# Layer-0 aggregation with node tiles summed in PSUM banks that a register names

## The chip, the cores and the metric

The kernel runs on one NeuronCore of one Trainium2 chip. The metric is the device time of one execution in microseconds, the median of the runs. The engines are TensorE (PE; PEld is its weight load), VectorE (DVE), ScalarE (ACT), GpSimd (POOL) and SyncE (SP, which here only starts DMAs).

## What is computed

Two layers of a graph network over 3125 nodes with 256 features and 50000 edges; each layer is a graph attention branch plus a linear attention branch, then a mixture of experts. The part touched here is the sum of the first layer's attention messages over each node's incoming edges, 8 heads of 32:

```
x = x + _L0_gnn_ref(xn, ..., edge_index) + _L0_mix_ref(xn[None], ...)[0]
x = x + _L0_ffn_ref(_layernorm(x, axis=-1)[None], ...)[0]
...
alpha = softmax over the edges of one dst
out = segment_sum(h[src] * alpha, dst, num_segments=N)
```

The kernel divides by the sum of the weights afterwards: every head carries a 33rd column of ones, so a row has 8 x 33 = 264 columns (`ROW0`).

## The kernel before

All is fp32 unless said. The edges are sorted by destination and cut into blocks of 256 (`EB`, `SUB` = 2 halves of 128). The 3125 nodes make 25 tiles of 128 (`NT`). A *window* is one block paired with one node tile. There are 196 blocks and 24 tile borders, so 220 windows (`W`); windows of one tile stand next to each other, and a tile of the first nodes has many windows, one of the last nodes few. `K.window` holds the tile number of each window, made in the stage `items` (function `items_project_l0`) by VectorE step by step.

The program is a chain of stages with a barrier between them. The stage of the change is `sum0` (function `aggregate_l0`). For each window w:

- SP loads 256 rows of 264 numbers from `edge_h0` into `rows[w % 10]` (264 KB), once PE has finished window w - 10.
- Messages: the rows are multiplied by the weights `al`, half by VectorE (`message`, L1716), half by GpSimd (L1690).
- One-hots: a 128 x 128 matrix for each half that tells which edge goes to which node of the tile. For four windows of five ScalarE makes it by an absolute distance (L1659) and a ReLU (L1667), for the fifth VectorE (L1722).
- PE multiplies one-hot and messages, two matmuls that accumulate in one of four PSUM banks (L1707). In the trace a fp32 matmul is two records, so a window is four records.
- VectorE adds the bank to `acc[:, window, :]` in SBUF (`add`, L1730). It reads the tile number from `K.window` into a register of its sequencer first (L1727) and PE may reuse the bank after that (`s_acc`).

Messages run four windows ahead of additions on VectorE. Each engine's loop body is 20 windows long (`J`) and runs 11 times. A read of a register from SBUF is a load, then register arithmetic for a range check and an assert; the trace calls them TENSOR_LOAD, FUSED_REGOPS and SEQ_ASSERT, on the engine's sequencer (DVEq, PEldq). The score stage before it (`edge_scores_l0`) has such a read on PE for every window (L991).

Of the kernel before, what the change touches and what calls it, by code (L numbers as in the profile page):

```python
# [20 lines left out]
I32 = mybir.dt.int32  # L21
FP8 = mybir.dt.float8e4
ALU = mybir.AluOpType
ACT = mybir.ActivationFunctionType
AX = mybir.AxisListType.X

P = 128
# [3 lines left out]
NT = -(-N // P)  # L31
# [3 lines left out]
EB = 256  # L35
NB = -(-E // EB)
W = NB + NT - 1
SUB = EB // P
# [18 lines left out]
ROW0 = H0 * (DH0 + 1)  # L57
# [2 lines left out]
FIRST = {H1: 16, 1: 0}  # L60
EARLY = {H1: 56, 1: 58}
KQ = 5
EARLY0 = 26
HELD_AT = 5120
PEN_AT = {H0: 9900, H1: 10300, 1: 3100}
# [73 lines left out]
def aligned(engine, first, last):  # L139

    return engine.bass.Fori(first, last, engines=[engine.engine], head_slot={engine.engine: 0})


class Steps:
# [54 lines left out]
def items_project_l0(prog, K, A):  # L199


    with Stage(prog, "items") as st:
# [5 lines left out]
        R = DH0 + 1  # L208
# [15 lines left out]
        passed = K.arena_a[:, 0:W * (NT - 1)].rearrange("p (w t) -> p w t", w=W)  # L224
        passed_c = st.sbuf("passed_c", [WP, WC, NT - 1])
        t_f = st.sbuf("t_f", [P, W])
        t_c = st.sbuf("t_c", [WP, WC])
        t_first = st.sbuf("t_first", [WP, WC])
        b_col = st.sbuf("b_col", [WP, WC, 3], I32)
# [156 lines left out]
        def _(dve):  # L386
            n = [0]

            def step(ins):
                n[0] += 1  # L390
                ins.then_inc(s_dve, 1)
                dve.wait_ge(s_dve, n[0])
# [46 lines left out]
            dve.tensor_scalar(clip[:, :, :], rel[:, :, :], -1.0, float(P), ALU.max, ALU.min).then_inc(s_key, 1)  # L439
            step(dve.tensor_reduce(t_f[:, :], passed[:, :, :], AX, ALU.add))  # L440
            step(dve.tensor_copy(K.window[:, :], t_f[:, :]))
            dve.wait_ge(s_key, 1)
            dve.wait_ge(s_rows, 32)
            dve.tensor_tensor(last[:, :, :], key[:, :, :], key_next[:, :, :], ALU.not_equal).then_inc(s_srcf, 1)
# [1174 lines left out]
def aggregate_l0(prog, K):  # L1619

    H, acc = H0, K.acc0
    R = DH0 + 1
    with Stage(prog, "sum0") as st:
        Q, U2, J = 10, 4, 20
        AHEAD = 4
        al = K.al[:, 0:WS * H].rearrange("p (s h) -> p s h", h=H)
        rows = K.xn[:, :, :].rearrange("p t d -> p (t d)")[:, 0:Q * SUB * ROW0].rearrange("p (q s r) -> p q s r", q=Q, s=SUB)
        by_dve = [j for j in range(J) if j % 5 == 4]  # L1630
        by_act = [j for j in range(J) if j not in by_dve]
        made = {j: n for n, j in enumerate(by_act)}
        hot = st.sbuf("hot", [P, Q, SUB, P])
        away = st.sbuf("away", [P, 2, SUB, P])
        one = st.sbuf("one", [P, 1])
        ps = st.psum("ps", [P, U2, 512])
        s_zero = st.sem("zero")
        s_rows = [st.sem(f"rows{q}") for q in range(Q)]
        s_one, s_away, s_hot, s_hot2, s_msg0, s_msg1, s_sum, s_acc = (st.sem(n) for n in ("one", "away", "hot", "hot2", "msg0", "msg1", "sum", "acc"))
        turns = W // J  # L1640
        block = st.block()

        @block.sync
        def _(sp):
            with aligned(sp, 0, turns) as i:
                for j in range(J):
                    w, q = i * J + j, j % Q
                    sp.wait_ge(s_sum, w + 1)
                    sp.dma_start(rows[:, q, :, :], K.edge_h0[bass.ds(w * EB, EB), :].rearrange("(s p) r -> p s r", p=P)).then_inc(s_rows[q], 16)

        @block.scalar
        def _(act):
            NA = len(by_act)

            def distance(i, n):
                w, d = i * J + by_act[n], i * NA + n
                act.wait_ge(s_hot, d + 1)
                for s in range(SUB):
                    ins = act.activation(away[:, n % 2, s, :], K.iota_row[:, :], ACT.Abs, bias=K.rel_col[:, bass.ds(w * SUB + s, 1)], scale=-1.0)  # L1659
                ins.then_inc(s_away, 1)  # L1660

            def one_hot(i, n):
                j = by_act[n]
                w, d = i * J + j, i * NA + n
                act.wait_ge(s_sum, w + 1)
                act.wait_ge(s_away, d + 1)
                act.activation(hot[:, j % Q, :, :], away[:, n % 2, :, :], ACT.Relu, bias=one[:, 0:1], scale=-1.0).then_inc(s_hot, 1)  # L1667

            act.sem_inc(s_hot, 2)
            act.wait_ge(s_one, 1)  # L1670
            distance(0, 0)
            with aligned(act, 0, turns - 1) as i:
                for n in range(NA):
                    distance(i + (n + 1) // NA, (n + 1) % NA)
                    one_hot(i, n)
            for n in range(NA):
                if n + 1 < NA:
                    distance(turns - 1, n + 1)
                one_hot(turns - 1, n)

        @block.gpsimd
        def _(pool):
            st.clear_stale(pool)
            with aligned(pool, 0, turns) as i:
                for j in range(J):
                    w, q = i * J + j, j % Q
                    pool.wait_ge(s_rows[q], 16 * (i * (J // Q) + j // Q + 1))
                    pool.nop(nofuse=True)
                    view = rows[:, q, 1, :].rearrange("p (h r) -> p h r", h=H)
                    pool.tensor_tensor(view, view, al[:, bass.ds(w * SUB + 1, 1), :].rearrange("p s h -> p (s h)").unsqueeze(2).broadcast_to([P, H, R]),  # L1690
                                       ALU.mult).then_inc(s_msg1, 1)

        @block.tensor
        def _(pe):
            pe.sem_inc(s_sum, Q)
            with aligned(pe, 0, turns) as i:
                for j in range(J):
                    w, q, u = i * J + j, j % Q, j % U2
                    if j in made:
                        pe.wait_ge(s_hot, i * len(by_act) + made[j] + 3)  # L1700
                    else:
                        pe.wait_ge(s_hot2, i * len(by_dve) + by_dve.index(j) + 1)
                    pe.wait_ge(s_msg0, w + 1)
                    pe.wait_ge(s_msg1, w + 1)
                    pe.wait_ge(s_acc, w + 1)
                    for s in range(SUB):
                        ins = pe.matmul(ps[:, u, 0:ROW0], lhsT=hot[:, q, s, :], rhs=rows[:, q, s, :], start=(s == 0), stop=(s == SUB - 1))  # L1707
                    ins.then_inc(s_sum, 1)

        @block.vector  # L1710
        def _(dve):
            def message(i, j):
                w, q = i * J + j, j % Q
                dve.wait_ge(s_rows[q], 16 * (i * (J // Q) + j // Q + 1))
                view = rows[:, q, 0, :].rearrange("p (h r) -> p h r", h=H)
                dve.tensor_tensor(view, view, al[:, bass.ds(w * SUB, 1), :].rearrange("p s h -> p (s h)").unsqueeze(2).broadcast_to([P, H, R]),  # L1716
                                  ALU.mult).then_inc(s_msg0, 1)

            def one_hot(i, j):
                w = i * J + j  # L1720
                dve.wait_ge(s_sum, w + 1)
                dve.tensor_tensor(hot[:, j % Q, :, :], K.rel_col[:, bass.ds(w * SUB, SUB)].unsqueeze(2).broadcast_to([P, SUB, P]),  # L1722
                                  K.iota_row[:, :].unsqueeze(1).broadcast_to([P, SUB, P]), ALU.is_equal).then_inc(s_hot2, 1)

            def add(i, j):
                w, u = i * J + j, j % U2
                window = dve.value_load(K.window[0:1, bass.ds(w, 1)], min_val=0, max_val=NT - 1)  # L1727
                dve.wait_ge(s_sum, w + 1 + Q)
                dve.wait_ge(s_acc, w + U2)
                dve.tensor_tensor(acc[:, window, :], acc[:, window, :], ps[:, u, 0:ROW0], ALU.add).then_inc(s_acc, 1)  # L1730

            dve.sem_inc(s_acc, U2)
            dve.memset(one[:, :], 1.0).then_inc(s_one, 1)
            dve.memset(acc, 0.0).then_inc(s_zero, 1)
            dve.wait_ge(s_zero, 1)
            for j in range(AHEAD):
                message(0, j)
            with aligned(dve, 0, turns - 1) as i:
                for j in range(J):
                    message(i + (j + AHEAD) // J, (j + AHEAD) % J)  # L1740
                    if (j + AHEAD) % J in by_dve:
                        one_hot(i + (j + AHEAD) // J, (j + AHEAD) % J)
                    add(i, j)
            for j in range(J):
                if j + AHEAD < J:
                    message(turns - 1, j + AHEAD)
                    if j + AHEAD in by_dve:
                        one_hot(turns - 1, j + AHEAD)
                add(turns - 1, j)
            dve.wait_ge(s_acc, W + U2)  # L1750


def first_best(dve, step, logits, bias, code, EX, tmp, best, hot, pick):
# [1110 lines left out]
def build(nc, A, out):  # L2864
    with ExitStack() as stack:
# [14 lines left out]
        K.last_col = prog.sbuf("last_col", [P, WS])  # L2880
        K.hi_col = prog.sbuf("hi_col", [P, WS], BF16)
        K.window = prog.sbuf("window", [P, W], I32)

        K.src_s = prog.dram("src_s", [NB, EB], I32)
        K.dst_s = prog.dram("dst_s", [NB, EB], I32)
# [91 lines left out]
```

## Time and profile before

| | us |
|---|---|
| median of 3 runs | 3234.79 |
| lowest and highest run | 3234.34, 3239.66 |
| span of the profiled execution | 3241.8 |
| busy in the span: PE, DVE, POOL, ACT | 2228.9, 2056.2, 1722.4, 1246.0 |

The profiled execution is one of its own and comes with its span only, 7.0 us above the median. Busy times are sums over the whole span; matmul ends are modelled, so that PE's records overlap. The engines' sequencers, which wait, branch and do register arithmetic, are not counted as busy.

### The profile page before, as it was taken

Reading aid. Unit: us, or ns where it says so; the run is one execution under the profiler, and the core shown is the slowest. Engines: PE = TensorE matmul, PEld = TensorE weight load, DVE = VectorE, ACT = ScalarE, POOL = GpSimd, SP = SyncE. Lnnn points to the kernel's source line nnn. Section 1 sums busy time; section 2 is a strip of 40 time slices with the busy share of each in tenths; the row PEclk is TensorE's granted clock in tenths of the full one; section 3 lists DMA queues with packets and bytes.
Section 4 is the critical chain, followed back from the end, with each engine's and each line's share of the span. In section 5 each row is a group of like instructions: output and inputs, shape, how many; then the busy total and the mean of one; then the engine's idle time right before and its main releaser. Section 6 shows DMA issues by size and latency. Waiting matters only on the chain. (4 is left out here: it accounts for less than half of the span.)

```text
span 3241.8 us, 48906 instructions
## 1 busy us (share of the span) xinstructions
PE 2228.9 (69%) x10992; PEld 1503.4 (46%) x10993; DVE 2056.2 (63%) x3849; ACT 1246.0 (38%) x3616; POOL 1722.4 (53%) x1802
## 2 busy tenths in 40 slices
PE   3635777767997389948673899997661766654693
PEld 2322333335555356535562677776551444433341
DVE  7587777778788343452677788887682666665221
ACT  2223333326775221234001666665201666652010
POOL 1586777733554301132554777774466777751213
PEclk9867787778999599979766999998765899885555
DMA  4768888874885278825996788886896555530454
GB/s 140 205 181 231 260 263 262 261 235 138 218 219 161 96 254 278 263 90 197 364 396 196 243 274 269 273 276 166 240 291 175 148 147 149 146 107 23 132 152 132
DMA packets 456713, 668.49 MB, mean 206 GB/s; under 512 B 67154, under 2 KB 334092, under 8 KB 456001
## 3 DMA queue, kind: packets, MB, share of 16 engines
q1 hardware_dynamic: 334017, 357.96, 36.3%
q0 software_dynamic: 87248, 261.86, 27.3%
q10 hardware_dynamic: 35296, 46.90, 4.1%
q8 instruction: 64, 1.05, 0.1%
q14 instruction: 88, 0.72, 0.1%
HBM read 491.69 MB, written 176.23 MB: 206 GB/s over the span
## 5 line engine op out<-in xcount | busy, mean ns | idle before, releaser
L1533 POOL DMA_INDIRECT xn<-table,src_col x572 | 595.8, 1042 | 180.6 <-issue 148.9
L1574 PE MATMUL sum_h_ps<-xn,sum_h_hot 128*128 128x261 f32 (+1 forms) x1936 | 526.5, 415 | 192.0 <-DVE xn L1588 128.8
L1574 PEld LDWEIGHTS sum_h_ps<-xn,sum_h_hot 128*128 128x128 f32 x1936 | 369.7, 201 | 341.3 <-DVE xn L1588 251.6
L1092 POOL DMA_INDIRECT arena_a<-table,src_col x264 | 265.6, 1006 | 267.7 <-issue 184.7
L978 POOL DMA_INDIRECT arena_b<-table,src_col x336 | 318.7, 949 | 111.7 <-issue 108.6
L1588 DVE TENSOR_TENSOR xn<-xn,al 128x514 f32<-128x514 f32 (+1 forms) x352 | 243.4, 692 | 167.9 <-DMA xn<-table,src_col 164.0
L1597 DVE TENSOR_TENSOR arena_a<-arena_a,sum_h_ps 128x522 f32 (+1 forms) x440 | 246.1, 559 | 62.1 <-issue 38.2
L1707 PE MATMUL sum_ps<-xn,sum_hot 128*128 128x264 f32 x880 | 245.4, 406 | 31.4 <-DVE arena_a L1730 10.4
L1690 POOL TENSOR_TENSOR xn<-xn,al 128x264 f32<-128x264 f32 x220 | 158.8, 723 | 168.5 <-DMA xn<-edge_h 165.5
L1009 ACT ACTIVATE xn<-score_ps_en 128x512 f32<-128x512 f32 x220 | 131.4, 597 | 291.1 <-PE score_ps_en L995 287.4
L999 PE MATMUL score_ps_hd<-arena_a,score_hot 128*128 x1320 | 238.8, 330 | 0.0
L1707 PEld LDWEIGHTS sum_ps<-xn,sum_hot 128*128 128x128 f32 x880 | 151.9, 191 | 124.6 <-issue 88.1
L995 PE MATMUL score_ps_en<-enc_rows,score_attr 30*128 30x256 bf16 x440 | 101.2, 317 | 130.8 <-DVE xn L1037 85.7
L1040 DVE TENSOR_REDUCE al<-xn 128x528 f32 (+1 forms) x220 | 154.7, 703 | 32.8 <-DVE xn L1037 32.0
L999 PEld LDWEIGHTS score_ps_hd<-arena_a,score_hot 128*128 128x128 bf16 x1320 | 129.1, 112 | 91.4 <-issue 61.3
L756 POOL DMA_INDIRECT xn<-table,src_col x104 | 124.9, 1201 | 84.8 <-issue 84.8
L1574 PE MATMUL sum_h_ps<-arena_b,sum_h_hot 128*128 128x261 f32 x704 | 166.8, 383 | 0.9 <-DVE arena_b L1588 0.6
L1559 ACT ACTIVATE xn<-xn,al 128x129 f32<-128x129 f32 x528 | 167.2, 388 | 0.0
L1555 ACT ACTIVATE xn<-al 128x4 f32<-128x4 f32 (+1 forms) x352 | 71.2, 203 | 238.3 <-DMA xn<-table,src_col 237.4
L1037 DVE TENSOR_TENSOR xn<-xn,score_ps_hd 128x528 f32<-128x528 f32 x220 | 153.4, 697 | 14.2 <-PE score_ps_hd L999 13.2
L1540 ACT ACTIVATE sum_h_away<-iota_row,rel_col 128x128 f32<-128x128 f32 x440 | 149.2, 386 | 11.1 <-DVE sum_h_one L1600 11.1
L2053 POOL DMA_DIRECT2D y_slots<-al x32 | 28.4, 888 | 220.0 <-DVE al L2029 219.9
(516 smaller groups left out, 4628.7 us busy)
## 6 DMA issues: line engine op xcount, KB each, us to landing
xn<-edge_h SPq DMA_DIRECT2D x220, 264.0 KB, 3.2
edge_h<-arena_b SPq DMA_DIRECT2D x84, 528.0 KB
arena_b<-kept SPq DMA_DIRECT2D x66, 516.0 KB, 5.4
xn_t<-edge_rows SPq DMA_DIRECT2D x110, 256.0 KB, 4.6
score_h_hot<-hots SPq DMA_DIRECT2D x220, 128.0 KB, 11.7
kept<-arena_a ACTq DMA_DIRECT2D x40, 516.0 KB, 9.1
xn<-kept SPq DMA_DIRECT2D x66, 257.0 KB
arena_a<-in_f_w SPq DMA_DIRECT2D x16, 1024.0 KB, 8.7
```

Of the source, the lines that this page charges most:

```text
L978: pool.indirect_dma_start(rows[:, q, k, :], None, K.table0[:, :], bass.IndirectOffsetOnAxis(ap=K.src_col[:, g * GS + k:g * GS + k + 1], ax ...
L999: ins = pe.matmul(ps_hd[:, m, s, 0:D + H], lhsT=hot[:, q, edges[s]], rhs=near[:, window, c, :], start=(c == 0), stop=(c == 2))
L1037: dve.tensor_tensor(prod[:, m, :].rearrange("p (s d) -> p s d", s=SUB), enc[:, m, :].rearrange("p (s d) -> p s d", s=SUB), ps_hd[:, m, :, ...
L1040: dve.tensor_reduce(al[:, bass.ds(w * SUB, SUB), :], prod[:, m, :].rearrange("p (s h r) -> p s h r", s=SUB, h=H), AX, ALU.add).then_inc(s_ ...
L1092: pool.indirect_dma_start(rows[:, q, s, :], None, table, bass.IndirectOffsetOnAxis(ap=K.src_col[:, w * SUB + s:w * SUB + s + 1], axis=0)). ...
L1533: pool.indirect_dma_start(rows[w][:, s, 0:RW], None, table, bass.IndirectOffsetOnAxis(ap=K.src_col[:, w * SUB + s:w * SUB + s + 1], axis=0 ...
L1559: ins = act.activation(cols, cols, ACT.Copy, scale=al[:, w * SUB + 1, h:h + 1])
L1574: ins = pe.matmul(ps[:, u, b, 0:part], lhsT=hot[:, w % QH, s, :], rhs=rows[w][:, s, b * part:(b + 1) * part], start=(s == 0), stop=(s == S ...
L1588: dve.tensor_tensor(view, view, al[:, bass.ds(w * SUB, HALF), :].rearrange("p s h -> p (s h)").unsqueeze(2).broadcast_to([P, HALF * H, RW ...
L1597: dve.tensor_tensor(out, out, ps[:, j % U2, :, 0:part], ALU.add).then_inc(s_acc, 1)
L1690: pool.tensor_tensor(view, view, al[:, bass.ds(w * SUB + 1, 1), :].rearrange("p s h -> p (s h)").unsqueeze(2).broadcast_to([P, H, R]), ALU ...
L1707: ins = pe.matmul(ps[:, u, 0:ROW0], lhsT=hot[:, q, s, :], rhs=rows[:, q, s, :], start=(s == 0), stop=(s == SUB - 1))
```

## The change

In `items` VectorE makes two more tables: `K.bank` with, for each window, tile number + 1 and tile number modulo 8, and `K.tile_end` with the number of windows up to each tile's end. In `sum0` the additions in SBUF are gone. PE first writes zeros into all eight banks; a window's two matmuls then accumulate (`start=False`) into bank (tile modulo 8), which a register names. The registers are read four windows at a time by `load_four` (its rows in the profile are those of L147). PE waits until `s_free` has reached the tile number + 1. ScalarE waits for each tile's last window, copies the bank to `acc` and writes zeros to it for the tile 8 further on. VectorE makes both one-hots by two comparisons with a column (L1700) and the whole message in one product (L1704). GpSimd does nothing in the stage.

```
+def load_four(engine, values, low, high):
+    return engine.bass.values_load_multi_w_load_instructions(values, engines=(engine.engine,), min_val=low, max_val=high)[1]
...
             step(dve.tensor_copy(K.window[:, :], t_f[:, :]))
+            step(dve.tensor_scalar(K.bank[:, 0, :], K.window[:, :], 1, None, ALU.add))
+            step(dve.tensor_scalar(K.bank[:, 1, :], K.window[:, :], BANKS - 1, None, ALU.bitwise_and))
+            step(dve.tensor_copy(key_i[:, :], key_t[:, :]))
+            step(dve.tensor_scalar(K.tile_end[:, 0:NT - 1], key_i[:, :], EB.bit_length() - 1, None, ALU.logical_shift_right))
+            step(dve.memset(K.tile_end[:, NT - 1:NT], W))
             dve.wait_ge(s_key, 1)
             dve.wait_ge(s_rows, 32)
...
         @block.scalar
-            distance(0, 0)
...
+            act.wait_ge(s_none, 1)
+            for t in range(NT):
+                end = act.value_load(K.tile_end[0:1, t:t + 1], min_val=1, max_val=W)
+                act.wait_ge(s_sum, end + Q)
+                act.activation(acc[:, t, :], ps[:, t % BANKS, 0:ROW0], ACT.Copy).then_inc(s_out, 1)
+                act.wait_ge(s_out, t + 1)
+                if t + BANKS < NT:
+                    act.activation(ps[:, t % BANKS, 0:ROW0], none[:, :], ACT.Copy).then_inc(s_free, 1)
...
         @block.tensor
             pe.sem_inc(s_sum, Q)
+            pe.wait_ge(s_none, 1)
+            for u in range(BANKS):
+                ins = pe.matmul(ps[:, u, 0:ROW0], lhsT=K.ident[:, :], rhs=none[:, :], start=True, stop=True)
+            ins.then_inc(s_free, BANKS)
             with aligned(pe, 0, turns) as i:
                 for j in range(J):
+                    if j % 4 == 0:
+                        needs = load_four(pe, K.bank[0:1, 0, bass.ds(w, 4)], 1, NT)
+                        banks = load_four(pe, K.bank[0:1, 1, bass.ds(w, 4)], 0, BANKS - 1)
+                    pe.wait_ge(s_hot, w + 1)
+                    pe.wait_ge(s_msg, w + 1)
+                    pe.wait_ge(s_free, needs[j % 4])
                     for s in range(SUB):
-                        ins = pe.matmul(ps[:, u, 0:ROW0], lhsT=hot[:, q, s, :], rhs=rows[:, q, s, :], start=(s == 0), stop=(s == SUB - 1))
+                        ins = pe.matmul(ps[:, bass.ds(banks[j % 4], 1), 0:ROW0].rearrange("p a c -> p (a c)"), lhsT=hot[:, q, s, :], rhs=rows[:, q, s, :],
+                                        start=False, stop=(s == SUB - 1), skip_group_check=True)
                     ins.then_inc(s_sum, 1)
...
         @block.vector
             def message(i, j):
+                dve.wait_ge(s_sum, w + 1)
+                for s in range(SUB):
+                    ins = dve.tensor_scalar(hot[:, q, s, :], K.iota_row[:, :], K.rel_col[:, bass.ds(w * SUB + s, 1)], None, ALU.is_equal)
+                ins.then_inc(s_hot, 1)
                 dve.wait_ge(s_rows[q], 16 * (i * (J // Q) + j // Q + 1))
+                view = rows[:, q, :, :].rearrange("p s (h r) -> p s h r", h=H)
+                dve.tensor_tensor(view, view, al[:, bass.ds(w * SUB, SUB), :].unsqueeze(3).broadcast_to([P, SUB, H, R]), ALU.mult).then_inc(s_msg, 1)
...
-            def add(i, j):
-                w, u = i * J + j, j % U2
-                window = dve.value_load(K.window[0:1, bass.ds(w, 1)], min_val=0, max_val=NT - 1)
-                dve.wait_ge(s_sum, w + 1 + Q)
-                dve.wait_ge(s_acc, w + U2)
-                dve.tensor_tensor(acc[:, window, :], acc[:, window, :], ps[:, u, 0:ROW0], ALU.add).then_inc(s_acc, 1)
```

PE's queue in the loop of `sum0`, before: one window after the loop's start, then the next. ISA and REGISTER_ALU are register instructions; brackets show the semaphores waited for.

```order
L1696 ISA
L1703 ISA [waits sum0_hot]
L1707 MATMUL sum_ps<-xn,sum_hot 128x264 [waits sum0_acc,sum0_msg1,sum0_msg0]
L1707 MATMUL sum_ps<-xn,sum_hot 128x264
L1700 REGISTER_ALU
L1703 REGISTER_ALU [waits sum0_hot]
```

PE's queue at the same place with the change, from the loop's start to the second window of a group of four:

```order
L1680 ISA
L147 TENSOR_LOAD bank
L147 ISA x9
L147 TENSOR_LOAD bank
L147 ISA x8
L1686 REGISTER_ALU
L1690 ISA [waits sum0_free,sum0_msg,sum0_hot]
L1690 MATMUL sum_ps<-xn,sum_hot 128x264 x2
L1686 REGISTER_ALU
```

Two loads of four numbers and 17 register instructions now stand ahead of every fourth window; each number has an arithmetic and an assert instruction of its own (8 of each per group, and an address between the loads).

VectorE's queue, before: a message, then the read of a window's number and its addition, then the next message.

```order
L1716 TENSOR_TENSOR xn<-xn,al 128x264
L1727 ISA
L1727 TENSOR_LOAD window
L1727 ISA x2
L1728 REGISTER_ALU
L1730 ISA [waits sum0_acc,sum0_sum]
L1730 TENSOR_TENSOR arena_a<-arena_a,sum_ps 128x264
L1716 ISA [waits sum0_rows6]
```

VectorE's queue with the change, one whole window:

```order
L1698 REGISTER_ALU
L1700 ISA [waits sum0_sum]
L1700 TENSOR_SCALAR sum_hot<-iota_row,rel_col 128x128
L1700 ISA
L1700 TENSOR_SCALAR sum_hot<-iota_row,rel_col 128x128
L1704 ISA [waits sum0_rows1]
L1704 TENSOR_TENSOR xn<-xn,al 128x528
```

Load and addition have left VectorE; what waits for PE there is now the first comparison, for a window ten back.

## Rows read from the trace of the kernel before

**Rows 1.** The page's head.
```profile
span 3241.8 us, 48906 instructions
```

**Rows 2.** Windows: stretch, length, busy us (count) of PE, PEld, DVE, ACT, POOL, clock, DMA, GB/s.
```profile
780.00:1020.00 240.00, 218.01 (x774) 131.01 (x775) 190.81 (x425) 176.58 (x474) 140.95 (x195) 1.00 0.82 218
1020.00:1040.00 20.00, 16.88 (x72) 12.63 (x70) 17.15 (x44) 6.85 (x18) 8.30 (x14) 1.00 0.47 137
```

**Rows 3.** Groups of instructions of the stage: busy us, mean ns, idle before.
```profile
L1707 PE MATMUL sum_ps<-xn,sum_hot 128*128 128x264 f32 x880 | 245.4, 406 | 31.4 <-DVE arena_a L1730 10.4 <-DVE xn L1716 8.8 <-POOL xn L1690 6.1
...
L1716 DVE TENSOR_TENSOR xn<-xn,al 128x264 f32<-128x264 f32 x220 | 118.7, 540 | 3.3 <-issue 2.4 <-DMA xn<-edge_h 0.8
L1730 DVE TENSOR_TENSOR arena_a<-arena_a,sum_ps 128x264 f32 x219 | 93.6, 427 | 50.0 <-issue 45.4 <-PE sum_ps L1707 1.6 <-DVE arena_a L1730 1.1
```

**Rows 4.** Waits in the stage: us in total, times, longest.
```profile
POOL xn L1690 <- DMA xn<-edge_h: 165.5, 186, 63.1
...
DVE arena_a L1730 <- issue: 45.4, 123, 0.5
...
PE sum_ps L1707 <- DVE arena_a L1730: 10.4, 32, 0.8
```

**Rows 5.** Timeline of DVE in the stage: start us, us.
```profile
900.26 0.43 DVE L1730 TENSOR_TENSOR arena_a<-arena_a,sum_ps 128x264 f32 x1 [0.39 <-issue]
900.61 0.43 DVE L1716 TENSOR_TENSOR xn<-xn,al 128x264 f32<-128x264 f32 x1
901.43 0.43 DVE L1730 TENSOR_TENSOR arena_a<-arena_a,sum_ps 128x264 f32 x1 [0.39 <-issue]
```

**Rows 6.** DVE's sequencer, line L1727: ns min/median/max, first and last start.
```profile
L1727 DVEq FUSED_REGOPS  x420: 46/190/206, 771.8 to 1038.0; - x140
L1727 DVEq TENSOR_LOAD <-window x220: 297/303/333, 771.9 to 1037.7; - x110
```

**Rows 7.** PE's sequencer in the score stage, L991: one read (561.15 to 562), then all.
```profile
L991 PEldq FUSED_REGOPS  x2: 42/96/151, 561.2 to 561.6; - x2
L991 PEldq TENSOR_LOAD <-window x1: 302/302/302, 561.3 to 561.3; - x1
L991 PEldq SEQ_ASSERT  x1: 18/18/18, 561.9 to 561.9; - x1
...
L991 PEldq TENSOR_LOAD <-window x220: 297/307/1542, 271.9 to 684.2; - x110
```

**Rows 8.** PE's sequencer in the stage: loop entry, loop edge, wait.
```profile
L1696 PEldq FUSED_REGOPS  x11: 50/50/50, 762.1 to 1016.6; - x11
...
L1696 PEldq COMPARE_BRANCH  x10: 207/208/221, 792.5 to 1016.4; - x10
...
L1705 PEldq EVENT_SEMAPHORE  x220: 51/51/2332, 766.6 to 1035.8; - x110
```

**Rows 9.** PE's drain in the first mixture of experts, and that stretch's windows row.
```profile
L2004 PEldq DRAIN  x8: 4075/4075/4075, 1168.2 to 1387.3; - x8
...
1168.20:1172.28 4.08, 4.03 (x19) 2.91 (x17) 1.00 0.24 86
```

**Rows 10.** Timeline at the stage's end, PE and DVE.
```profile
1031.61 5.58 PE L1707 MATMUL sum_ps<-xn,sum_hot 128*128 128x264 f32 x24 [0.24 <-POOL xn L1690]
...
1038.51 0.43 DVE L1730 TENSOR_TENSOR arena_a<-arena_a,sum_ps 128x264 f32 x1 [0.40 <-DVE arena_a L1730]
```

**Rows 11.** Timeline of DVE in earlier stages: products, comparisons with a column.
```profile
60.80 0.62 DVE L433 TENSOR_SCALAR xn<-xn,items_t_first 110x256 f32<-110x256 f32 x2
...
135.22 3.14 DVE L847 TENSOR_TENSOR arena_a<-arena_a,mix_gain 128x512 f32<-128x512 f32 x5
```

**Rows 12.** Timeline of PE at the stage's start.
```profile
769.20 1.25 PE L1707 MATMUL sum_ps<-xn,sum_hot 128*128 128x264 f32 x2 [8.76 <-DVE xn L1716]
```

**Rows 13.** ACT's copies from PSUM in the next stage, line L1861.
```profile
L1861 ACT ACTIVATE xn_t<-route_ps_x x25: 358/383/383, 1050.3 to 1081.8; 128x256 f32<-128x256 f32 x25
```

**Rows 14.** Timeline of DVE in `items`, where the new tables are made.
```profile
70.38 0.69 DVE L444 TENSOR_TENSOR xn<-xn 110x512 f32<-110x512 f32 x1 [0.84 <-DMA xn<-key_flat]
```

More of the change, by code:

```diff
@@ L62 @@
 KQ = 5
+BANKS = 8
 EARLY0 = 26
@@ L226, in items_project_l0 @@
         t_f = st.sbuf("t_f", [P, W])
+        key_i = st.sbuf("key_i", [P, NT - 1], I32)
         t_c = st.sbuf("t_c", [WP, WC])
@@ L1625, in aggregate_l0 @@
     with Stage(prog, "sum0") as st:
-        Q, U2, J = 10, 4, 20
-        AHEAD = 4
+        Q, J = 10, 20
         al = K.al[:, 0:WS * H].rearrange("p (s h) -> p s h", h=H)
         rows = K.xn[:, :, :].rearrange("p t d -> p (t d)")[:, 0:Q * SUB * ROW0].rearrange("p (q s r) -> p q s r", q=Q, s=SUB)
-        by_dve = [j for j in range(J) if j % 5 == 4]
-        by_act = [j for j in range(J) if j not in by_dve]
-        made = {j: n for n, j in enumerate(by_act)}
         hot = st.sbuf("hot", [P, Q, SUB, P])
[L1634 to L1637, printed above, removed]
+        none = st.sbuf("none", [P, ROW0])
+        ps = st.psum("ps", [P, BANKS, 512])
+        s_none = st.sem("none")
         s_rows = [st.sem(f"rows{q}") for q in range(Q)]
-        s_one, s_away, s_hot, s_hot2, s_msg0, s_msg1, s_sum, s_acc = (st.sem(n) for n in ("one", "away", "hot", "hot2", "msg0", "msg1", "sum", "acc"))
+        s_hot, s_msg, s_sum, s_free, s_out = (st.sem(n) for n in ("hot", "msg", "sum", "free", "out"))
         turns = W // J
@@ L1652, in _ @@
         def _(act):
[L1653 to L1670, printed above, removed]
-            distance(0, 0)
[L1672 to L1679, printed above, removed]
+            act.wait_ge(s_none, 1)
[6 more added lines that the diff above has]
+                    act.activation(ps[:, t % BANKS, 0:ROW0], none[:, :], ACT.Copy).then_inc(s_free, 1)
         @block.gpsimd
@@ L1683, in _ @@
             st.clear_stale(pool)
[L1684 to L1691, printed above, removed]
         @block.tensor
@@ L1732, in _ @@
[L1732 to L1738, printed above, removed]
-                for j in range(J):
[L1740 to L1750, printed above, removed]
+                view = rows[:, q, :, :].rearrange("p s (h r) -> p s h r", h=H)
+                dve.tensor_tensor(view, view, al[:, bass.ds(w * SUB, SUB), :].unsqueeze(3).broadcast_to([P, SUB, H, R]),
+                                  ALU.mult).then_inc(s_msg, 1)
@@ L1753, in first_best @@
+            dve.memset(none[:, :], 0.0).then_inc(s_none, 1)
+            with aligned(dve, 0, turns) as i:
+                for j in range(J):
+                    message(i, j)
 def first_best(dve, step, logits, bias, code, EX, tmp, best, hot, pick):
@@ L2882, in build @@
         K.window = prog.sbuf("window", [P, W], I32)
+        K.bank = prog.sbuf("bank", [P, 2, W], I32)
+        K.tile_end = prog.sbuf("tile_end", [P, NT], I32)
         K.src_s = prog.dram("src_s", [NB, EB], I32)
```

17 lines of the change are left out of this document (1 added, 16 removed).

## Prediction

> **What bounds the kernel now.** I read the windows first. The stage `sum0` runs from about 761 to 1039 us of a span of 3241.8 us [rows 1]. From 780 to 1020 us no engine is full: PE shows 218 of 240 us, but its ends are modelled; VectorE 191, ScalarE 177, GpSimd 141, DMA 0.82 [rows 2]. So the limit is a chain, not an engine's own work. PE first: at the stage's end 24 matmul records, six windows, take 5.58 us with nothing in the way [rows 10]. The ends of records overlap; 19 others start within 4.08 us [rows 9], 0.215 us apart at 256 columns, so a window of four records at 264 columns needs 0.89 us. 220 windows would be 196 us, and the stage takes 1038.9 - 769.2 = 270 us from its first matmul to the end of the last addition [rows 10, 12]. The waits say who holds PE: it waits for the addition L1730 (10.4 us in 32 waits), while the addition waits for "issue" (45.4 us), which is VectorE's own sequencer, and GpSimd idles for its rows, which nobody misses [rows 4]. In VectorE's timeline the two operations follow at 0.35 us, then comes a hole: addition to addition is 1.17 us [rows 5]. The hole is the read of the window's number: load 0.303 us and a range check of up to 0.19 us, in the sequencer, in each of 220 windows [rows 6]. Messages average 540 ns and additions 427 ns [rows 3]; the same message takes 0.43 us in the quiet stretch [rows 5], so clashes cost too. VectorE's sequencer paces the stage.
>
> **What goes away.** 220 additions, 220 reads on VectorE, the clearing of `acc`, 220 GpSimd multiplications. VectorE now makes two one-hots of 128 columns and one message of 528 per window. Five 512-column products take 3.14 us [rows 11], 0.63 each with the last one's tail, so 0.63 at 528 columns without it. Two scalar comparisons of 256 columns take 0.62 us [rows 11], 0.31 each; with half the columns 0.21 (an estimate, the fixed part kept). VectorE: 0.63 + 2 x 0.21 = 1.05 us per window. Its register work (four dynamic addresses of some 0.15 us) lies beside that. It runs up to ten windows ahead of PE, and its rows land earlier, so it bounds nothing while PE is slower than 1.05 us. ScalarE empties a bank in about 0.38 us [rows 13] and clears one, 25 times, with eight banks between it and PE: hidden, unless PE laps eight tiles.
>
> **What arrives on PE's queue.** Per four windows two reads of four numbers, each number with its range check, and per window an add, a wait on two semaphores and a bank address. The trace has PE's prices, in the score stage: address 42 ns, load 302, range arithmetic 151, assert 18 [rows 7]. From the load's start at 561.3 to the assert's at 561.9 are 0.6 us for 0.453 us of work: two gaps of some 0.06 us. So an address costs 0.10, a range check 0.151 + 0.018 + two gaps = 0.29, and four of them 1.15 us. A window costs an add 0.09, a wait 0.051 [rows 8] + 0.06, an address and the handing over of the matmuls 0.13: 0.33 us, four 1.31 us.
>
> The load of four words is in no row of this trace. From below it is the one-word load, 0.303 us [rows 6, 7]. From above it is four of them, 1.21 us. Which end is nearer? The range arithmetic takes 190 ns on VectorE and 151 on PE [rows 6, 7], so the sequencers differ in speed by a quarter; but their loads take the same 0.303 and 0.307 us in the median. The load is thus mostly a trip to memory, not sequencer steps, and no row shows a sequencer doing two things at once. [...] This trace has only loads of one register, 0.30 us, and can't show the slope.
>
> Sum for PE: a read of four 0.10 + 0.90 + 0.06 + 1.15 = 2.21; two 4.42; with 1.31 a group of four windows takes 5.73 us, against 3.56 us of array work. Five groups and the loop's edge (branch 0.208 [rows 8], an add, an address: 0.37) make a turn of 29.0 us; eleven, 319.2. This is a floor only if the queue holds what the sequencer hands over ahead. It does: a drain begins 4.08 us before its end, with 17 and more matmul records still to start [rows 9]; four windows are 16.
>
> Start: PE's loop was entered at 762.1 and its first instruction ran at 766.6 [rows 8]. Eight clearing matmuls and a wait go ahead, +0.5: 767.1, with the first window handed over 4.7 us later. The first matmul was at 769.2 [rows 12], held by rows and messages that now come by then, so this read is the delay. Sequencer's end 767.1 + 319.2 = 1086.3; its last group's first window goes out 0.98 us before, the array takes 3.56, the last matmul's tail and the ScalarE copy 0.6: 1089.5. Before, the last addition ended at 1038.9 [rows 10]. Change +50.6 us. In the stage `items`, five small VectorE instructions (about 1.2 us by their neighbours) stand where it now waits 0.84 us for a DMA [rows 14]: +0.3. The profiled span is 3241.8 us, the runs' median 3234.8, 7 less; the difference carries over, span 3292.7, time 3234.8 + 50.9 = 3285.7, say 3286.
>
> **Rivals.**
> *One trip brings four words* (0.303 us). Reads cost 1.61, a group 4.53, a turn 23.0, eleven 253.2: the end is at 1023.5, -15.4 us, 3220. For it: the load may fetch the line once. Against: the loads' equal time on unequal sequencers. Each 0.1 us on a load of four is 11 us (110 loads); the sign turns at 0.44 us. [...] No row decides between them.
> *In between*, load near 0.44 us: no change, 3235.
> *Reads and checks both cheap*: with one trip and 0.05 us of arithmetic per further check, as in an address, a group is 3.9 us and VectorE's 1.05 us (4.2 for four) paces: 231 us from about 769, the end near 1003: 3199. Against: the arithmetic took 151 and 190 ns wherever it ran [rows 6, 7].
> *Four full trips*, 1.21 us: 34 us on top, 3320.
> *The clock falls.* The array would be busy 3.56 of 5.73 us. It was granted 1.00 through 780 to 1020 us [rows 2] with 0.89 of 1.23. [...] A fall in parts of the stage would mostly be absorbed, since 3.56 of 5.73 leaves room for a mean of 0.62.
> *The queue holds one window only*: +0.8 us per group, +44, 3330; against it the drain [rows 9].
> *Loads stretched as in the score stage*, where the longest took 1542 ns beside a median of 307 [rows 7]. VectorE's loads in this stage, under the same DMA traffic, never passed 333 [rows 6]. It adds to the reads, in no way of its own.
>
> **How the numbers follow.** My forecast (a load of 0.75 to 1.07 us) has 0.55, its own range 3268 to 3305. One trip 0.28. In between 0.06. All cheap 0.03. Four full trips, clock and queue 0.08 together. To 3212 at the low end, since that takes in nearly all of the one-trip case (its own slack, 0.02 us per window, is 5 us), and to 3306 at the high end, 8 in 10 are inside. A measurement of this kernel tells 0.2%, 6.5 us, from nothing. Faster 0.31, same 0.06, slower 0.63.
>
> **What would show it.** 110 loads L147 on PE's sequencer, near 900 ns in the median; 440 range checks with arithmetic near 151 ns. PE idle for "issue" some 2.2 us in each group, about 120 us in all; about 1 us each if one trip is enough. VectorE waiting for PE (L1700 for `s_sum`), its two comparisons and a message within 1.05 us. ScalarE and GpSimd nearly idle; the clock at 1.00. The stage some 320 us from the first matmul. I am wrong in the first place if the load is near 0.3; in the second if VectorE never waits.

## The result: 0.4% faster, where 1.6% slower was forecast

The changed kernel took 3225.5 us in the median of 14 runs (3216.62 to 3230.42), the kernel before 3236.19 in 14 beside it. The ratio is 0.9964, 95% interval 0.9954 to 0.9973: 11.7 us less (0.0036 x 3236). The forecast was 3286, range 3212 to 3306, with 0.63 on slower. The time lies in the range; the sign is wrong. The rival "one trip brings four words" gave 3220.

### The profile page after: what moved, and what is told of

The parts are those of the page before. It is cut to its first block and busy times, and to the rows that moved or that the text cites. A ratio compares the mean times of both kernels' runs of the same rounds, so it can differ in the third digit from the quotient of the medians.

```text
span 3225.9 us, 47516 instructions
## 1 busy us (share of the span) xinstructions
PE 2203.5 (68%) x11008; PEld 1518.6 (47%) x11009; DVE 2066.2 (64%) x4029; ACT 1065.4 (33%) x3130; POOL 1554.9 (48%) x1582
## 5 line engine op out<-in xcount | busy, mean ns | idle before, releaser
L1690 PE MATMUL sum_ps<-xn,sum_hot 128*128 128x264 f32 x880 | 212.0, 395 | 50.3 <-DVE sum_hot L1700 33.8
L1690 PEld LDWEIGHTS sum_ps<-xn,sum_hot 128*128 128x128 f32 x880 | 163.7, 191 | 98.7 <-issue 73.1
L1704 DVE TENSOR_TENSOR xn<-xn,al 128x528 f32<-128x528 f32 x220 | 155.0, 704 | 27.8 <-DMA xn<-edge_h 26.0
```

Of the source, the lines that this page charges most:

```text
L1690: ins = pe.matmul(ps[:, bass.ds(banks[j % 4], 1), 0:ROW0].rearrange("p a c -> p (a c)"), lhsT=hot[:, q, s, :], rhs=rows[:, q, s, :], start ...
L1704: dve.tensor_tensor(view, view, al[:, bass.ds(w * SUB, SUB), :].unsqueeze(3).broadcast_to([P, SUB, H, R]), ALU.mult).then_inc(s_msg, 1)
```

## The profile after

The head of the page, and four stretches of the stage by windows (length, busy us (count) of PE, PEld, DVE, ACT and POOL, granted clock, DMA share, GB/s), as in [rows 1, 2]:

```profile
span 3225.9 us, 47516 instructions
...
761.00:780.00 19.00, 14.45 (x53) 10.96 (x54) 13.97 (x43) 0.00 (x0) 0.00 (x0) 0.91 0.80 247
780.00:900.00 120.00, 97.73 (x411) 75.77 (x411) 109.09 (x313) 4.71 (x12) 0.00 (x0) 1.00 0.80 229
900.00:1010.00 110.00, 88.76 (x373) 68.42 (x372) 98.63 (x280) 10.19 (x26) 0.00 (x0) 1.00 0.81 230
1010.00:1028.00 18.00, 14.94 (x64) 11.50 (x62) 9.58 (x28) 1.56 (x4) 0.00 (x0) 1.00 0.40 115
```

ScalarE and GpSimd are nearly idle, as forecast, and the clock is at 1.00 from 780 us on (0.91 in the 19 us before). VectorE shows 109 of 120 us and is the fullest engine; whoever reads only this would name it as the bound. The groups of the stage and its waits, which answer to [rows 3, 4]:

```profile
L1690 PE MATMUL sum_ps<-xn,sum_hot 128*128 128x264 f32 x880 | 212.0, 395 | 50.3 <-DVE sum_hot L1700 33.8 <-issue 8.8 <-DVE xn L1704 6.2
L1704 DVE TENSOR_TENSOR xn<-xn,al 128x528 f32<-128x528 f32 x220 | 155.0, 704 | 27.8 <-DMA xn<-edge_h 26.0
L1700 DVE TENSOR_SCALAR sum_hot<-iota_row,rel_col 128x128 f32<-128x128 f32 x440 | 104.8, 280 | 0.5 <-issue 0.5
L1664 ACT ACTIVATE arena_a<-sum_ps 128x264 f32<-128x264 f32 x25 | 9.8, 390 | 250.4 <-PE sum_ps L1690 250.4
```
```profile
PEld sum_ps L1690 <- issue: 73.1, 56, 3.0
PE sum_ps L1690 <- DVE sum_hot L1700: 33.8, 39, 1.3
DVE xn L1704 <- DMA xn<-edge_h: 26.0, 62, 4.5
```

PE is said to wait for one-hots, and VectorE for rows. PE's sequencer tells another story. Its instructions in the stage (ns min/median/max, first and last start): the reads, the add, the wait, and the loop's counter, one per turn of 20 windows, as in [rows 6 to 8]. The second L1688 row is the same wait from 790 us to the end:

```profile
L147 PEldq FUSED_REGOPS  x539: 42/146/156, 762.1 to 1022.9; - x180
L147 PEldq SEQ_ASSERT  x440: 18/18/18, 762.3 to 1023.1; - x147
L147 PEldq TENSOR_LOAD <-bank x110: 328/332/346, 761.7 to 1021.7; - x110
...
L1686 PEldq ALU_OP  x220: 32/32/36, 765.0 to 1024.2; - x110
...
L1688 PEldq EVENT_SEMAPHORE  x220: 51/51/2161, 765.1 to 1024.3; - x110
L1688 PEldq EVENT_SEMAPHORE  x200: 51/51/51, 793.1 to 1024.3; - x100
...
L1680 PEldq ALU_OP  x11: 32/32/32, 789.3 to 1024.5; - x11
```

The load of four words takes 332 ns, not 900; the checks' arithmetic 146 and the asserts 18 ns, as priced (151 and 18). The wait L1688 takes 51 ns each of the last 200 times, and from 790 to 1024 us no pause between two of the sequencer's instructions is longer than 0.16 us: it always finds its semaphores already up, and nothing holds it where it hands matmuls over. That makes it the pace of the stage. From 789.3 to 1024.5 us are ten turns, 23.52 us each; a turn is five groups of four windows and the loop's edge. With one trip for four words I had 23.0. The same counter of the kernel before:

```profile
L1696 PEldq ALU_OP  x11: 32/32/32, 792.4 to 1035.9; - x11
```

That is 24.35 us a turn. Eleven turns at 0.83 us less are 9.1 us. The stage also starts its matmuls 1.7 us earlier than in [rows 12] and ends 11.2 us earlier, at 1027.7 instead of 1038.9 [rows 10]. PE and ScalarE at the start and the end:

```profile
767.48 4.88 PE L1690 MATMUL sum_ps<-xn,sum_hot 128*128 128x264 f32 x13 [2.55 <-DVE xn L1704]
...
1023.47 3.82 PE L1690 MATMUL sum_ps<-xn,sum_hot 128*128 128x264 f32 x16 [0.80 <-issue]
...
1027.33 0.39 ACT L1664 ACTIVATE arena_a<-sum_ps 128x264 f32<-128x264 f32 x1 [2.28 <-PE sum_ps L1690]
```

The profiled spans differ by 15.9 us, 4 more than the runs (11.7); the stage agrees with the runs, so I put the rest down to two single executions.

## The experiments

All ratios are to the kernel before, measured beside each one on the same chip; that kernel's median differed from chip to chip, 3236.2 to 3246.1 us, so that times of different rows are compared by their ratios. "Turn" is 20 windows in the stage, from PE's loop counter in each trace as above, ten turns divided by ten. The last column is (ratio - 1) x 3236, the median of before.

| kernel | ratio, 95% interval | turn, us | us against before |
|---|---|---|---|
| before | 1 | 24.35 | 0 |
| changed | 0.9964 [0.9954, 0.9973] | 23.52 | -11.7 |
| e1_unchecked | 0.9846 [0.9834, 0.9859] | 20.22 | -50 |
| e2_third_load | 0.9971 [0.9959, 0.9984] | 23.51 | -9 |
| e3_gpsimd_half | 1.0034 [1.0020, 1.0047] | 25.62 | +11 |
| e4_before_read_four | 0.9947 [0.9933, 0.9962] | 23.29 | -17 |
| e5_unchecked_gpsimd | 0.9953 [0.9939, 0.9967] | 22.54 | -15 |
| e6_before_four_unchecked | 0.9842 [0.9829, 0.9855] | 19.38 | -51 |
| e7_live_third | 1.0039 [1.0024, 1.0054] | 25.41 | +13 |
| e8_gpsimd_fifth | 0.9880 [0.9866, 0.9894] | 21.01 | -39 |
| e9_one_word | 1.0419 [1.0403, 1.0436] | 37.32 | +136 |
| e10_ten_words | 1.0323 [1.0308, 1.0339] | 34.15 | +105 |
| e11_before_unchecked | 0.9833 [0.9818, 0.9848] | 19.69 | -54 |
| e12_four_shifted_one | 1.0179 [1.0149, 1.0209] | 29.75 | +58 |
| e13_four_shifted_two | 1.0185 [1.0154, 1.0215] | 29.75 | +60 |
| e14_two_words | 1.0260 [1.0234, 1.0287] | 32.85 | +84 |

### Who paces the changed stage

**e1**, the four checks on the bank's number left out:

```
-banks = load_four(pe, K.bank[0:1, 1, bass.ds(w, 4)], 0, BANKS - 1)
+banks = pe.bass.values_load_multi_w_load_instructions(K.bank[0:1, 1, bass.ds(w, 4)], ...,
+                                                      skip_runtime_bounds_check_because=...)[1]
```

> The changed kernel with the range check of the bank's number left out (the read of four stays): four checks fewer in each group of four windows; the sums are the same. Theory A, PE's sequencer paces the changed stage: it hands over a group in 4.62 us with no variation in the trace of after, and each check has 0.151 + 0.018 us and two gaps, 0.287 in all, so a group falls to 3.47 us. VectorE then paces at the 1.01 us per window that it shows where it doesn't wait: 222 us after the first rows at 766.5, stage end near 991 in place of 1027.7, some 36 us less, about 3189. The first matmuls' waits turn from the sequencer to VectorE. Theory B, VectorE and its rows (26 us of waits for transfers in after) pace already: no change, 3225 within 4. Theory C, the row transfers can't go faster than some 1.10 us per window: about 3209.

It took 3192.47 us, 38 less than the changed kernel (0.0118 x 3236). Theory A holds, B and C fall. In its windows row VectorE is busy without a gap and the DMA goes up to 0.91; the counter gives 20.2 us, which is 20 x 1.01; and PE's sequencer now does wait, up to 0.65 us:

```profile
780.00:980.00 200.00, 187.25 (x792) 146.45 (x793) 200.00 (x595) 15.29 (x39) 0.00 (x0) 1.00 0.91 268
...
L1680 PEldq ALU_OP  x11: 32/32/32, 785.7 to 987.9; - x11
...
L1689 PEldq EVENT_SEMAPHORE  x199: 51/51/651, 780.2 to 979.0; - x199
```

**e2 and e7**, a third read of four. In e2 its values were unused:

> The changed kernel with a third read of four words, unchecked and unused, in each group of four windows. Theory A (PE's sequencer paces, a read of four is one trip): address 0.10, load 0.33, gap 0.06, 55 times: +27 us, about 3252. The price in the prediction (0.9 us for four words) would give +58 us, 3284. Theory B (VectorE and its rows pace): within 5 us of 3225.

The trace of e2 has 110 loads, the changed kernel's number: the unused load had never become an instruction. So e2 only measures the changed kernel a second time (0.9971 beside 0.9964). In e7 the third load's values pick the bank:

```
+third = <as e1's read, unchecked>
-ps[:, bass.ds(banks[j % 4], 1), 0:ROW0]
+ps[:, bass.ds(third[j % 4], 1), 0:ROW0]
```

> The changed kernel with a third read of four words in each group, unchecked, whose numbers are the ones that pick the bank (in e2 the third read was unused and the trace shows that it was not in the program: 110 loads, as in the changed kernel, so e2 is a second measurement of that one). Theory A (PE's sequencer paces, a read of four is one trip): 0.10 + 0.33 + 0.06 = 0.49 us, 55 times, +27 us: about 3252. At the price in the prediction (0.9 us for four) it would be +58, 3284. If VectorE or its rows paced: within 5 us of 3225.

```profile
L1686 PEldq TENSOR_LOAD <-bank x55: 328/333/348, 765.6 to 1044.2; - x55
...
L1680 PEldq ALU_OP  x11: 32/32/32, 791.8 to 1045.9; - x11
```

24 us more than the changed kernel (0.0075 x 3236), 27 expected. Per group 1.89 / 5 = 0.38 us: the load and its gap; the address that I had added was already at hand.

**e3**, half of each message on GpSimd again:

```
+pool.tensor_tensor(view, view, <al of half 1>, ALU.mult).then_inc(s_msg1, 1)
 pe.wait_ge(s_msg, w + 1)
+pe.wait_ge(s_msg1, w + 1)
-view = rows[:, q, :, :]...    +view = rows[:, q, 0, :]...
```

> The changed kernel with the second half of each message multiplied on GpSimd again, as before the change, so that VectorE has about 0.25 us less per window. Theory A (PE's sequencer paces): no change, 3225 within 4; VectorE waits longer for PE. Theory B (VectorE paces at its mean of 1.17 us per window): down to 1.0 us or less, 30 us faster, 3195.

Both theories missed: 23 us slower than the changed kernel. What I had not counted is the third wait on PE's sequencer: a turn is 2.10 us longer, 0.105 per window, which is a wait's 0.051 and a gap; 220 of them are 23 us. So theory A's bound is right and my edit was not free of it. But VectorE is not as much lighter as I had thought either: its comparisons, with their longest at 739 ns, average 441 ns instead of 280. The last two rows are one of the two waits on PE's sequencer and the windows row:

```profile
L1709 DVE TENSOR_SCALAR sum_hot<-iota_row,rel_col 128x128 f32<-128x128 f32 x440 | 176.7, 441 | 2.2 <-issue 1.6 <-PE sum_ps L1699 0.6
L1713 DVE TENSOR_TENSOR xn<-xn,al 128x264 f32<-128x264 f32 x220 | 103.7, 471 | 27.3 <-DMA xn<-edge_h 24.9
...
L1709 DVE TENSOR_SCALAR sum_hot<-iota_row,rel_col x440: 272/276/739, 762.4 to 1044.2; 128x128 f32<-128x128 f32 x147
...
L1696 PEldq EVENT_SEMAPHORE  x188: 51/51/51, 782.2 to 1019.4; - x188
...
780.00:1010.00 230.00, 170.21 (x714) 131.56 (x713) 209.54 (x551) 13.74 (x35) 132.13 (x180) 1.00 0.74 211
```

VectorE's two groups add up to 1.27 us per window (176.7 + 103.7 in 220), next to PE's 1.28; but its operations overlap in the records, it is busy for 209.5 of 230 us only, and no wait on PE's sequencer is longer than 51 ns. So PE's sequencer alone paces e3 too. What VectorE needs beside GpSimd is read from e5 and e8, with PE's sequencer relieved as in e1.

> e1 (bank's number unchecked; 3192 measured, VectorE busy all the time at 1.01 us per window) with the second half of each message multiplied on GpSimd, as in e3. PE's sequencer: 3.47 us of work per group and 0.43 for the third wait, 3.9 us, 0.98 per window. Theory D, VectorE and GpSimd hold each other up (in e3 the comparison of 128 columns took 441 ns in the mean beside GpSimd's multiplications, 280 without them): VectorE needs 0.44 + 0.44 + 0.47, less a little overlap, about 1.25 us per window, and paces: 45 to 60 us more than e1, about 3240. Rival: the stretched comparisons of e3 were VectorE filling time that it had, and it goes at 0.98 with PE's sequencer: 5 to 10 us less than e1, 3185.

> e1 with the whole message of every fifth window on GpSimd, and none of the others. PE's sequencer: one more addition per window for the count that it waits for, 3.47 + 0.37 = 3.84 us per group, 0.98 per window with the edge. VectorE: 0.8 x 1.01 + 0.2 x 0.56 = 0.92 us without clashes. If GpSimd's 1.4 us in each five windows slows VectorE as in e3 (0.16 us on a comparison, some two or three of them in reach), VectorE is at 1.0 and nothing is gained: 3192 within 5. Without clashes: 0.98, 6 us less, 3186.

e5 took 3217.6 us in the median of five executions (a sixth took 6822.6 us, for a reason that isn't known, and is left out here and in the ratio). That is 35 more than e1 by the ratios, with VectorE busy in all of 780 to 980 us: theory D, milder than its 45 to 60, since VectorE needs 1.13 us per window (22.54 / 20) and not the 1.25 that I had added up with too little overlap. In e8 VectorE is busy in all of that stretch too, the comparison averages 355 ns, a turn is 21.01 us in place of 20.22, and it is 11 us slower than e1, where its two theories gave no change and 6 us less: even a fifth of the messages on GpSimd costs more than it takes off VectorE.

```profile
780.00:980.00 200.00, 168.70 (x706) 130.04 (x704) 200.00 (x534) 13.34 (x34) 129.65 (x178) 1.00 0.83 239
```
```profile
L1714 DVE TENSOR_SCALAR sum_hot<-iota_row,rel_col 128x128 f32<-128x128 f32 x440 | 136.0, 355 | 0.5 <-issue 0.5
```

The rows are e5's windows row and e8's comparison. Most comparisons of e3 still take 276 ns (the median) and some up to 739. The long ones stand beside GpSimd: in e3's trace the 179 comparisons that overlap no GpSimd operation take 274 ns in the mean and 285 at most, the 261 that overlap one 555 in the mean; in e8 it is 273 (379 of them) and 865 (61). By what means GpSimd holds them up is not shown.

### What paced the kernel before

**e4**, the kernel before, VectorE's window numbers read four at a time:

```
-window = dve.value_load(K.window[0:1, bass.ds(w, 1)], min_val=0, max_val=NT - 1)
+if j % 4 == 0:
+    windows[:] = load_four(dve, K.window[0:1, bass.ds(w, 4)], 0, NT - 1)
+window = windows[j % 4]
```

> The kernel before with one edit: VectorE reads the window numbers four at a time, with their range checks; nothing of the change itself. Theory A (a read of four is one trip, and the reads on VectorE's sequencer were what paced the stage before): its sequencer goes from 1.166 to about 0.83 us per window (three loads of 0.303 with address and gap fewer in four windows); its own operations, about 1.0 us with clashes, pace, and the burst of four checks shows as a hole of up to 1 us in four windows: 1.05 to 1.1 us per window in place of 1.23, 30 to 40 us less, about 3200. Rival: the burst holds back the additions so that PE's two windows of slack run out, and the gain is under 10 us, 3228.

17 us less than before, between the two theories. **e6** is e4 without the checks, **e11** the kernel before with one word per read, as it was, and without its check:

```
+window = dve.bass.values_load(K.window[0:1, bass.ds(w, 1)], ..., skip_runtime_bounds_check_because=...)
```

> The kernel before with VectorE's window numbers read four at a time, without their range checks. e4, with the checks, was 17 us faster than before: its trace shows a hole of 1.6 us on VectorE behind each read, four checks in a row at 0.28 us, in a group of 4.7 us. Theory A (VectorE's sequencer holds the chain): the four checks go, about 1.1 us a group; what is left is VectorE's own 1.1 us per window (message 0.57, addition 0.42, a fifth of 0.56), 4.4 us a group or a little over: 10 to 20 us less than e4, about 3208 to 3215. Rival: PE and its four PSUM slots hold the chain (PE waits 33 us for additions and the additions 33 us for PE in e4): under 5 us less than e4, about 3222.

> The kernel before with one edit: the range check of VectorE's window number left out; it still reads one word per window. VectorE's sequencer: 1.166 us less the check's 0.19 + 0.02 and gaps, about 0.28: 0.89 per window, under VectorE's own operations (1.1 us with the clashes). If the check alone was what the sequencer had too much: nearly the gain of e6, 40 to 50 us less than before, about 3190. If the load's trip in front of every addition still holds the chain: half of it, 25 us less, 3212.

```profile
L146 DVEq TENSOR_LOAD <-window x55: 339/344/392, 772.7 to 981.0; - x55
```
```profile
L1727 DVEq TENSOR_LOAD <-window x220: 297/303/330, 771.1 to 985.8; - x110
...
880.00:980.00 100.00, 96.34 (x410) 73.95 (x410) 96.69 (x226) 88.92 (x244) 70.14 (x103) 1.00 0.93 275
```

The first row is e6's, the others e11's. e6 took 3186.13 us and e11 3183.5: 51 and 54 less than before. That is 34 less than e4 where e6's theory A gave 10 to 20, and a little more than the 40 to 50 of e11's first theory. With the check gone, reading four at once adds nothing that the runs can tell (0.31 us a turn less, but a time that is 3 us longer, within the intervals). The hole on VectorE [rows 5] was the check that comes on top of the load; the 0.30 us of the load alone fit beside the message that is running. e11 is one edit to the kernel before and beats both kernels, the changed one by 42 us (0.0131 x 3236); in its stretch PE, VectorE and the DMA are all at 0.93 or more, so the chain there has little idle time left. e4 shows the other side: four checks in a row stop VectorE's hand-over for longer than its queued work lasts, and eat much of what three loads fewer give. Behind most of the reads of four its trace has a hole of about 1 us, as here:

```profile
906.58 0.43 DVE L1737 TENSOR_TENSOR arena_a<-arena_a,sum_ps 128x264 f32 x1 [1.02 <-PE sum_ps L1712]
```

The row names PE, but in e6, without the checks, a comparable wait for PE is gone (1.3 us in 200).

### What a load costs

> The changed kernel with its two numbers read one word at a time, in every window, checks as before. Theory A (a load is one trip of 0.30 us plus some 0.01 per further word; PE's sequencer paces): a window costs 2 x (0.10 + 0.303 + 0.06 + 0.287) + 0.33, 1.83 us, four 7.3 in place of 4.62: 2.7 us a group, +148 us, about 3374. [...]

> The changed kernel with reads of ten words, two in ten windows, checks as before. [...] The sequencer's work is 2 x (0.10 + 0.39 + 0.06) + 20 x 0.287 + 10 x 0.33 = 10.1 us for ten windows, 1.01 per window in place of 1.17. If PE's queue holds what is handed over ahead of a burst of 6.8 us of reads: 1.03 per window, 32 us less than the changed kernel, about 3194. If it holds some four windows (16 matmuls), the array runs dry in each burst: 3.6 us of queued work against 6.8 us, ten windows in about 12 us, and the time is that of the changed kernel or a little more, 3225 to 3240.

e9 uses `bass.ds(w, 1)` in every window, e10 `bass.ds(w, 10)` at `j % 10 == 0`. e9 came out at 3372 (3374 expected), its load at 302 ns. e10 missed by 100 us. Its loads, first one of the first half of a turn, then two of the second half, then all:

```profile
L147 PEldq TENSOR_LOAD <-bank x1: 1098/1098/1098, 761.3 to 761.3; - x1
...
L147 PEldq TENSOR_LOAD <-bank x2: 2413/2420/2426, 777.5 to 782.9; - x2
...
L147 PEldq TENSOR_LOAD <-bank x44: 1078/1756/2427, 761.3 to 1124.5; - x44
...
PE sum_ps L1690 <- issue: 42.2, 6, 7.0
...
880.00:980.00 100.00, 64.63 (x231) 51.53 (x230) 61.72 (x177) 4.71 (x12) 0.00 (x0) 0.80 0.54 158
```

The 0.39 us in the expected sum is 0.303 + 9 x 0.01, an estimate from the loads of one word and of four (302 and 332 ns). No run shows it: ten words take 1.08 or 2.41 us, in turn. And the bursts run PE dry, up to 7.0 us at a time (the waits row), and the granted clock is 0.80 in the mean of the windows row. (PE stood still from 902 to 906.7 us, for one; the clock was 1.00 until 904 and 0.50 from 905 to 911, with PE at work again from 906.7 on, and 1.00 from 912 on.) The longer loads are 2 x (1.09 - 0.39) + 2 x (2.41 - 0.39) = 5.4 us in a turn, 60 us in eleven. With them the sequencer's own instructions add up to 26.0 us a turn (2 x 10.1 + 5.4 + 0.37); the turn is 34.15. The other 8.1 us it stands still behind a window's matmuls, where its pause is 0.08 us in the changed kernel and up to 1.5 us in this one. I read that as PE's queue, empty at the end of a burst and full soon after it; how much of the 8.1 us the slower clock adds isn't separated. The reads of the first half start at a multiple of 16 bytes, those of the second at 8 bytes past one. Three more kernels test this; the first two move the table by one and two words:

```
-K.bank = prog.sbuf("bank", [P, 2, W], I32)
+K.bank = prog.sbuf("bank", [P, 2, W + 4], I32)
-needs = load_four(pe, K.bank[0:1, 0, bass.ds(w, 4)], 1, NT)
+needs = load_four(pe, K.bank[0:1, 0, bass.ds(w + 1, 4)], 1, NT)
```

> The changed kernel with the table of bank numbers moved up by one word (4 bytes) in its row, so that each read of four starts 4 bytes past a multiple of 16; same values, same reads. In the run with ten words the loads took 1.08 us where they start at a multiple of 16 bytes (every second one) and 2.41 us where they start 8 bytes past one. Theory F, a load fetches four words in one trip only where they are a whole aligned block of 16 bytes, and else word by word at 0.23 to 0.26 us each (10 words aligned: 4+4+1+1, 0.30 + 3 x 0.26; not aligned: ten, 0.30 + 9 x 0.235): a load here takes 1.01 us, a group 4.62 + 2 x 0.68 - 0.09 (one addition falls away, since w+1 is at hand) = 5.9 us, +70 us, about 3295. Theory G, the length of ten words alone made those loads long: 0.33 us here, 3220.

> As the one before, with the table moved up by two words (8 bytes). Theory F with single words: a load takes 1.01 us and the time is +75 us, 3300. If words also come in aligned pairs: 0.56 us, a group 5.08 us, +25 us, 3250. Theory G: 0.33 us, 3225.

> The changed kernel with reads of two words, two in every two windows. Theory F with single words: a load takes 0.54 us; two windows cost 2 x (0.10 + 0.54 + 0.06) + 4 x 0.287 + 0.65 = 3.2 us, four 6.4 in place of 4.62, +98 us, about 3323. If an aligned pair comes in one trip: a load 0.31 us, four windows 5.5 us, +47 us, about 3272.

The loads of e12, e13 and e14:

```profile
L147 PEldq TENSOR_LOAD <-bank x110: 997/1002/1017, 761.3 to 1088.6; - x110
```
```profile
L147 PEldq TENSOR_LOAD <-bank x110: 997/1002/1024, 763.1 to 1089.9; - x110
```
```profile
L147 PEldq TENSOR_LOAD <-bank x220: 533/544/563, 761.1 to 1124.9; - x110
```

Theory F with single words gave 70, 75 and 98 us more than the changed kernel; by the ratios they are 70, 72 and 96 (0.0215, 0.0221 and 0.0296 x 3236). The same four words, 4 or 8 bytes off, take 1002 ns instead of 332, and the kernel is then 1.8% slower than before. A pair takes 544, also where it lies within such a block.

## Why the prediction was wrong

- **What bounds the kernel before: right.** VectorE's sequencer paced it; e11 takes one check per window from it and gains 54 us.
- **The failed step: the 0.90 in "a read of four 0.10 + 0.90 + 0.06 + 1.15 = 2.21".** That was my estimate, and no run shows it for four whole, aligned words: their load took 0.332 us. The term was 110 x 0.9 and measures 110 x 0.332, 62.5 us less; with it the sum gives 50.9 - 62.5 = -11.6 us, measured -11.7 (interval -8.7 to -14.9). That the two agree to 0.1 us is luck: the next points have errors of 2.0 and -1.3 us in it. (The one-trip rival had 0.303, hence its -15.4 for the stage.) What spoke for a value near the upper end was that loads of one word take the same on two sequencers (303 and 307 ns [rows 6, 7]), so they are a trip. The equal times hold, but they say nothing on how many words a trip brings. The three words after the first add 0.030 us in all in an aligned block of four (0.332 - 0.302); where the words are not such a block, a second adds 0.24 (0.544 - 0.302) and each of three 0.233 (1.002 - 0.302).
- **PE's sequencer as the pace of the changed stage: right.** e7 and e3 move the time by what they put there, e1 by what it takes until VectorE's bound comes. Checks (0.29 us) and the window's 0.33 us hold; a turn is 23.52 us, and 23.34 by my terms with the load at 0.332: 2.0 us in eleven turns.
- **The start: misread, at little cost.** I let the first reads wait behind PE's clearing matmuls until 767.1. They began at 761.7 (the load's first start); then the first wait held for 2.16 us (the longest of L1688) and the next three for 0.73 to 0.79, since the first messages come at VectorE's pace; the counter came only 27.6 us after that load, 4.1 more than a turn. So the loop in effect began at 765.8, 1.3 us early, and this takes back most of what the turns are longer.
- **VectorE, ScalarE, clock, `items`: right.** VectorE's own pace is 1.01 us (1.05 forecast), the copy 0.39, the clock 1.00 from 780 us on, `items` +0.34 us in the profile (0.3 forecast): the row that started at 70.38 [rows 14] now does so at 70.72, behind the five small ones.

```profile
69.55 0.27 DVE L449 TENSOR_SCALAR bank<-window 128x220 int32<-128x220 int32 x1
...
70.72 0.69 DVE L456 TENSOR_TENSOR xn<-xn 110x512 f32<-110x512 f32 x1
```

- **"VectorE waiting for PE (L1700 for `s_sum`)": shown under another name.** The row transfer waits for the same semaphore as the comparisons, which fill the time until the rows land; so VectorE's record is a wait for the DMA, 26 us. In e7, where only PE got more work, it grew to 46.0:

```profile
L1706 DVE TENSOR_TENSOR xn<-xn,al 128x528 f32<-128x528 f32 x220 | 154.9, 704 | 47.6 <-DMA xn<-edge_h 46.0
```

A wait for a transfer can be a wait for whoever let the transfer start.
- **The rivals' other prices.** "Reads and checks both cheap" expected VectorE to pace at 1.05; e1 comes to that state by another way, at 3192. That the clock would fall was not seen in the changed kernel, but in e10, at 0.80 in the mean of its row, where PE ran dry for up to 7 us, and in e12 and e13, at 0.92 and 0.93. In these two it cost nothing that the turn shows, 29.75 us where 5.9 us a group and the edge give 29.9: the array had room, as the prediction says of a fall in parts of the stage. e12's windows row:

```profile
780.00:1000.00 220.00, 156.83 (x587) 119.86 (x588) 158.06 (x448) 9.42 (x24) 0.00 (x0) 0.92 0.64 181
```

The chances were 0.28 for one trip against 0.55; nothing in the trace of before could have told more, since the kernel before reads one word at a time everywhere. So the time lies in the range only because the range took in this rival. The mistake was to choose a middle value between ends of which the lower was a mechanism of its own.

## What to carry to other kernels

Price register work on the engine that issues it, read by read: a run-time check of a loaded number (0.28 us: arithmetic 190 ns, assert 23 ns and gaps) cost the kernel before more than the load (0.30 us), which could hide (e11: 54 us less without the check, the load still there). Look first at whether the range is already known; removing one check per window was worth 4.6 times this whole change. Read small tables in whole blocks of four words that start at a multiple of 16 bytes (332 ns against 1002), and spread the reads, since a burst of checks stops the hand-over of everything behind it (a hole of about 1 us on VectorE in e4; PE dry for up to 7.0 us in e10). To find the pace of a stage, take the loop counter's period in the sequencer and compare it with the sum of the sequencer's own instructions; the waits named for the data engines follow from it. If the sequencer's own waits are all at their shortest, as here at 51 ns, and nothing holds it elsewhere, it is the pace.

## What the runs showed of the hardware

- A register load from SBUF takes 302 ns for one word (e9), 544 for two (e14), 1002 for four at 4 or 8 bytes past a multiple of 16 (e12, e13), 332 for four at a multiple of 16 (the changed kernel); ten take 1.08 us there (e10; 4 + 4 + 1 + 1 in four trips would be 0.30 + 3 x 0.26) and 2.41 us 8 bytes past (0.30 + 9 x 0.235), though two aligned blocks lie within those ten. That pairs and rests go word by word is read from these times; that all table rows start at a multiple of 16 is inferred from the uniform 332.
- VectorE's comparison of 128 columns, 280 ns in the mean with GpSimd idle (the changed kernel), averages 441 beside GpSimd multiplications of 264 columns and reaches 739 (e3); VectorE then needs 1.13 us per window with half the message (e5) and 1.01 with all of it alone (e1).
- One more semaphore wait on PE's sequencer costs 0.105 us, in each window, also when the semaphore is already up (e3: a turn of 20 windows 2.10 us longer, every wait 51 ns).
